# One root for both layer norms, statistics inside the scaling block, and seven experts' keys formed during the first search

### What does this kernel compute?

```python
def _layernorm(x, axis=-1, eps=1e-05):
    m = jnp.mean(x, axis=axis, keepdims=True)
    v = jnp.var(x, axis=axis, keepdims=True)
    return (x - m) / jnp.sqrt(v + eps)

def layer_norm(x, g, b):                       # LN_EPS = 1e-05
    mu = jnp.mean(x, axis=-1, keepdims=True)
    var = jnp.var(x, axis=-1, keepdims=True)
    return (x - mu) / jnp.sqrt(var + LN_EPS) * g + b

def balanced_assignment(scores):               # T = 8192 tokens, E = 8 experts
    T, E = scores.shape
    C = T // E
    taken = jnp.zeros((T,), dtype=bool)
    parts = []
    for e in range(E):
        s = jnp.where(taken, -jnp.inf, scores[:, e])
        _, idx = jax.lax.top_k(s, C)
        parts.append(idx)
        taken = taken.at[idx].set(True)
    return jnp.concatenate(parts)

def ffn(x):
    feat = x.reshape(-1, 128)
    norm = layer_norm(feat, ln_g, ln_b)
    scores = norm @ centroids.T
    sort_by_expert = balanced_assignment(scores)
    routed = feat[sort_by_expert].reshape(8, 1024, 128)
    h = layer_norm(routed, ln_g, ln_b)
    h = gelu(einsum('ecd,edf->ecf', h, w1) + b1)
    h = einsum('ecf,efd->ecd', h, w2) + b2
    return (routed + h) back in token order

x = x + attention_a(_layernorm(x))
x = x + ffn(_layernorm(x))
x = x + attention_b(_layernorm(x))
x = x + ffn(_layernorm(x))
```

### Which lines change?

The first norm leaves variance v and divides by sqrt(v + eps); the second divides by the root of v / (v + eps) + eps. The product of the two divisors is sqrt(v (1 + eps) + eps * eps), which is now taken in one step with the second norm's shift; the first norm's own root is taken beside it, and its scale and shift are formed by VectorE behind the scaling of the second group. GpSimd waits for these before it forms its two columns. The separate block is gone. At the end of the phase only expert 0's keys are formed; those of experts 1 to 7, and seven of the ten setup instructions, are run in the waits of expert 0's search.

```diff
--- before.py
+++ after.py
@@ -162,58 +162,6 @@
         sp.dma_start(dst, src).then_inc(k["b_consts"], 16)
 
 
-def statistics(nc, sem, k, tag, twice=False):
-
-
-
-    with ExitStack() as ctx:
-        def sb(name, shape, dt=F32):
-            return ctx.enter_context(nc.sbuf_tensor(f"{name}_{tag}", shape, dt))
-
-        halves = k["halves"]
-        moment = sb("moment", [P, TILES])
-        gap = sb("gap", [P, TILES])
-        gap2 = sb("gap2", [P, TILES])
-        var = sb("var", [P, TILES])
-        std = k["std_1"] if twice else sb("std", [P, TILES])
-        msum = sb("msum", [P, TILES])
-        eps = sb("eps", [P, 1])
-        step = sem(f"stat_step_{tag}")
-        var_done = sem(f"var_done_{tag}")
-        std_done = sem(f"std_done_{tag}")
-        with nc.Block() as block:
-            @block.vector
-            def _(dve):
-                link = Chain(dve, step)
-                link(dve.memset(eps[:], EPS))
-                link(dve.tensor_tensor(moment[:], halves[:, :, 2], halves[:, :, 5], ALU.add))
-                link(dve.tensor_tensor(gap[:], halves[:, :, 1], halves[:, :, 4], ALU.subtract))
-                link(dve.tensor_tensor(msum[:], halves[:, :, 1], halves[:, :, 4], ALU.add))
-                link(dve.tensor_tensor(gap2[:], gap[:], gap[:], ALU.mult))
-
-                dve.scalar_tensor_tensor(var[:], gap2[:], D / 4.0, moment[:], ALU.mult, ALU.add).then_inc(var_done, 1)
-
-                dve.wait_ge(std_done, 1)
-                link(dve.reciprocal(k["rstd"][:], std[:]))
-                link(dve.scalar_tensor_tensor(k["shift"][:], msum[:], -0.5, k["rstd"][:], ALU.mult, ALU.mult))
-                if twice:
-
-                    link(dve.tensor_tensor(gap[:], var[:], k["rstd"][:], ALU.mult))
-                    dve.tensor_tensor(var[:], gap[:], k["rstd"][:], ALU.mult).then_inc(var_done, 1)
-                    dve.wait_ge(std_done, 2)
-                    link(dve.reciprocal(gap2[:], k["std_2"][:]))
-                    link(dve.tensor_tensor(k["rstd_2"][:], k["rstd"][:], gap2[:], ALU.mult))
-                    link(dve.tensor_tensor(k["shift_2"][:], k["shift"][:], gap2[:], ALU.mult))
-
-            @block.scalar
-            def _(act):
-                act.wait_ge(step, 1)
-                for n in range(2 if twice else 1):
-                    act.wait_ge(var_done, n + 1)
-                    out = k["std_2"] if n else std
-                    act.activation(out[:], var[:], ACT.Sqrt, bias=eps[:], scale=1.0 / D).then_inc(std_done, 1)
-
-
 def attention_a(nc, sem, d, k):
 
 
@@ -714,9 +662,20 @@
         def ps(name):
             return ctx.enter_context(nc.psum_tensor(f"{name}_{tag}", [P, 512], F32))
 
-        k = {**k, "rstd_2": sb("rstd_2", [P, TILES]), "shift_2": sb("shift_2", [P, TILES]),
-             "std_1": sb("std_1", [P, TILES]), "std_2": sb("std_2", [P, TILES])}
-        statistics(nc, sem, k, tag, twice=True)
+        k = {**k, "rstd_2": sb("rstd_2", [P, TILES]), "shift_2": sb("shift_2", [P, TILES])}
+        halves = k["halves"]
+        moment = sb("moment", [P, TILES])
+        gap = sb("gap", [P, TILES])
+        gap2 = sb("gap2", [P, TILES])
+        msum = sb("msum", [P, TILES])
+        var = sb("var", [P, TILES])
+        std_1 = sb("std_1", [P, TILES])
+        std_both = sb("std_both", [P, TILES])
+        eps = sb("eps", [P, 2])
+        stat_step = sem(f"stat_step_{tag}")
+        var_done = sem(f"var_done_{tag}")
+        std_done = sem(f"std_done_{tag}")
+        first_ready = sem(f"first_scale_ready_{tag}")
         norm = [sb(f"norm{i}", [P, GROUP, WIDTH]) for i in range(NB)]
         back = sb("back", [P, TILES, 2])
         moved = sb("moved", [P, TILES])
@@ -724,8 +683,9 @@
         scores = k["scores"]
         sc_t = [sb(f"sc_t{i}", [P, P]) for i in range(2)]
         p_sct = [ps(f"p_sct{i}") for i in range(NB)]
-        flip = sb("flip", [P, E, TILES], I32)
-        key = sb("key", [P, E, TILES], I32)
+        flip = sb("flip", [P, 1, TILES], I32)
+        key = sb("key", [P, 1, TILES], I32)
+        low = sb("low", [P, 1, TILES], I32)
         p_t = [ps(f"p_t{i}") for i in range(2)]
         p_sc = [ps(f"p_sc{i}") for i in range(2)]
         norm_done = sem(f"norm_done_{tag}")
@@ -773,9 +733,10 @@
             def _(pool):
                 for b in range(NB):
                     pool.memset(norm[b][:, :, D:WIDTH], 0.0).then_inc(cleared, 1)
-                pool.tensor_scalar(moved[:], k["std_1"][:], 1.0, None, ALU.add).then_inc(back_step, 1)
+                pool.wait_ge(first_ready, 2)
+                pool.tensor_scalar(moved[:], k["rstd"][:], 1.0, None, ALU.add).then_inc(back_step, 1)
                 pool.wait_ge(back_step, 1)
-                pool.tensor_tensor(back[:, :, 0], moved[:], k["std_2"][:], ALU.mult).then_inc(back_step, 1)
+                pool.tensor_tensor(back[:, :, 0], moved[:], std_both[:], ALU.mult).then_inc(back_step, 1)
                 pool.wait_ge(back_step, 2)
                 pool.tensor_tensor(moved[:], k["shift_2"][:], back[:, :, 0], ALU.mult).then_inc(back_step, 1)
                 pool.wait_ge(back_step, 3)
@@ -791,6 +752,26 @@
 
             @block.vector
             def _(dve):
+                link = Chain(dve, stat_step)
+                dve.memset(eps[:, 0:1], EPS).then_inc(var_done, 1)
+                dve.memset(eps[:, 1:2], EPS * EPS).then_inc(var_done, 1)
+                link(dve.tensor_tensor(gap[:], halves[:, :, 1], halves[:, :, 4], ALU.subtract))
+                link(dve.tensor_tensor(gap2[:], gap[:], gap[:], ALU.mult))
+                link(dve.tensor_tensor(moment[:], halves[:, :, 2], halves[:, :, 5], ALU.add))
+
+                dve.scalar_tensor_tensor(var[:], gap2[:], D / 4.0, moment[:], ALU.mult, ALU.add).then_inc(var_done, 1)
+                link(dve.tensor_tensor(msum[:], halves[:, :, 1], halves[:, :, 4], ALU.add))
+
+                dve.wait_ge(std_done, 1)
+                link(dve.reciprocal(k["rstd_2"][:], std_both[:]))
+                link(dve.scalar_tensor_tensor(k["shift_2"][:], msum[:], -0.5, k["rstd_2"][:], ALU.mult, ALU.mult))
+
+                def first_scale():
+                    dve.wait_ge(std_done, 2)
+                    dve.reciprocal(k["rstd"][:], std_1[:]).then_inc(first_ready, 1)
+                    dve.wait_ge(first_ready, 1)
+                    dve.scalar_tensor_tensor(k["shift"][:], msum[:], -0.5, k["rstd"][:], ALU.mult, ALU.mult).then_inc(first_ready, 1)
+
                 def turn(g, b, i):
                     dve.wait_ge(stored[b], ROOM + 16 * i)
                     dve.wait_ge(turned, g + 1)
@@ -798,6 +779,8 @@
                         n = GROUP * g + j
                         dve.tensor_scalar(norm[b][:, j, 0:D], k["x"][:, at(n), :].rearrange("p a e -> p (a e)"), k["rstd_2"][:, at(n)],
                                           k["shift_2"][:, at(n)], ALU.mult, ALU.add).then_inc(norm_done, 1)
+                    if g == 1:
+                        first_scale()
                     if g >= NB:
                         place(g - NB, b)
 
@@ -812,15 +795,16 @@
 
 
                 dve.wait_ge(placed, steps + 2)
-                dve.tensor_scalar(flip[:], scores[:].bitcast(I32), 31, -2**31, ALU.arith_shift_right, ALU.bitwise_or).then_inc(kept, 1)
+                mine = scores[:, 0:1, :].bitcast(I32)
+                dve.tensor_scalar(flip[:], mine, 31, -2**31, ALU.arith_shift_right, ALU.bitwise_or).then_inc(kept, 1)
                 dve.wait_ge(kept, 1)
-                dve.tensor_tensor(key[:], scores[:].bitcast(I32), flip[:], ALU.bitwise_xor).then_inc(kept, 1)
+                dve.tensor_tensor(key[:], mine, flip[:], ALU.bitwise_xor).then_inc(kept, 1)
                 dve.wait_ge(kept, 2)
                 dve.tensor_scalar(flip[:], key[:], 16, 0xffff, ALU.arith_shift_right, ALU.bitwise_and).then_inc(kept, 1)
-                dve.tensor_scalar(scores[:].bitcast(I32), key[:], 0xffff, None, ALU.bitwise_and).then_inc(kept, 1)
+                dve.tensor_scalar(low[:], key[:], 0xffff, None, ALU.bitwise_and).then_inc(kept, 1)
                 dve.wait_ge(kept, 4)
-                dve.tensor_copy(k["high_key"][:], flip[:]).then_inc(kept, 1)
-                dve.tensor_copy(k["low_key"][:], scores[:].bitcast(I32)).then_inc(kept, 1)
+                dve.tensor_copy(k["high_key"][:, 0:1, :], flip[:]).then_inc(kept, 1)
+                dve.tensor_copy(k["low_key"][:, 0:1, :], low[:]).then_inc(kept, 1)
 
             @block.tensor
             def _(pe):
@@ -863,6 +847,9 @@
             @block.scalar
             def _(act):
                 act.wait_ge(k["norm_consts"], 16 * 3)
+                act.wait_ge(var_done, 3)
+                act.activation(std_both[:], var[:], ACT.Sqrt, bias=eps[:, 1:2], scale=(1.0 + EPS) / D).then_inc(std_done, 1)
+                act.activation(std_1[:], var[:], ACT.Sqrt, bias=eps[:, 0:1], scale=1.0 / D).then_inc(std_done, 1)
 
                 def turn(g, b, i):
                     act.wait_ge(turned, g + NB + 1)
@@ -942,6 +929,8 @@
```

(40 more changed lines are left out.)

### Where does the old version spend its time?

The page is one execution under the profiler, slowest core; times in us unless marked ns, Lnnn a source line. Parts: engine busy times, 40 slices in busy tenths (PEclk is TensorE's granted clock), DMA queues, the critical chain, the costliest instruction groups (busy, mean ns, idle before and its releaser), DMA issues. The chain is left out here.

```text
span 1326.4 us, 34010 instructions
## 1 busy us (share of the span) xinstructions
PE 1122.2 (85%) x11612; PEld 734.3 (55%) x11612; DVE 878.6 (66%) x2747; ACT 677.6 (51%) x1452; POOL 775.3 (58%) x829
## 2 busy tenths in 40 slices
PE   4999999999999996647998994869999635999996
PEld 1444444444444443434776773759998324677674
DVE  7677777777777775777788602765556768777720
ACT  3777766777776764401433453575555400343353
POOL 2878887877888785102555674645554102466675
PEclk8999999999999998856999997879999755999998
DMA  8000000000000000410221223200000410122221
GB/s 193 2 1 0 0 0 0 0 0 0 0 0 0 0 1 2 144 33 21 60 58 56 79 72 95 59 1 0 0 0 0 135 42 19 47 61 61 61 84 40
DMA packets 55851, 47.32 MB, mean 36 GB/s; under 512 B 13142, under 2 KB 47190, under 8 KB 55772
## 3 DMA queue, kind: packets, MB, share of 16 engines
q1 hardware_dynamic: 44748, 27.92, 7.6%
q0 software_dynamic: 8192, 17.84, 4.8%
q10 hardware_dynamic: 2832, 0.54, 0.3%
HBM read 28.44 MB, written 17.83 MB: 35 GB/s over the span
## 5 line engine op out<-in xcount | busy, mean ns | idle before, releaser
L349 POOL TENSOR_TENSOR patt_aa<-patt_aa,causal_aa 128x512 f32<-128x512 f32 x256 | 319.3, 1274 | 73.4 <-DVE patt_aa L528 71.5
L528 DVE TENSOR_TENSOR patt_aa<-p_second_aa,first_aa 128x512 f32<-128x512 f32 x384 | 247.5, 686 | 133.9 <-ACT first_aa L424 130.5
L424 ACT ACTIVATE first_aa<-p_first_aa 128x512 f32<-128x512 f32 x384 | 208.6, 596 | 135.9 <-PE p_first_aa L627 132.1
L627 PE MATMUL p_second_aa<-q_t_aa,k_t_aa 32*128 32x512 f32 x768 | 234.8, 641 | 0.0
L627 PE MATMUL p_first_aa<-q_t_aa,k_t_aa 32*128 32x512 f32 x768 | 217.1, 641 | 15.1 <-ACT first_aa L424 14.8
L1423 POOL DMA_INDIRECT rows_e<-norm_rows,index_e x128 | 124.5, 973 | 163.7 <-DVE index_e L1119 126.5
L646 PEld LDWEIGHTS p_z_aa<-patt_aa,v_aa 128*32 128x32 f32 x3072 | 72.2, 109 | 147.5 <-issue 79.6
L1386 ACT ACTIVATE hid_e<-p_h_e,b_e 128x512 f32<-128x512 f32 x128 | 88.6, 692 | 116.3 <-PE p_h_e L1255 116.3
L1255 PE MATMUL p_h_e<-rows_t_e,w_e 128*128 128x512 f32 x256 | 144.5, 675 | 0.1
L1340 PE MATMUL p_cnt_e<-reach_e,ones_e 128*128 128x120 bf16 x896 | 84.6, 250 | 69.7 <-DVE reach_e L1183 69.5
L1376 ACT ACTIVATE rows_t_e<-p_t_e,bias,gain 128x512 f32<-128x512 f32 x32 | 24.9, 779 | 210.7 <-PE p_t_e L1246 210.7
(11 more groups left out here) (260 smaller groups left out, 2065.4 us busy)
## 6 DMA issues: line engine op xcount, KB each, us to landing
norm_rows<-norm_n SPq DMA_DIRECT2D x32, 288.0 KB, 2.8
w_e<-L_ffn_w SPq DMA_DIRECT2D x32, 256.0 KB
x<-L_attn_a_x SPq DMA_DIRECT2D x8, 512.0 KB, 5.4
x<-ffn_rows SPq DMA_DIRECT2D x7, 512.0 KB, 6.8
rows_e<-norm_rows,index_e POOLq DMA_INDIRECT x128, 2.6
ffn_rows<-yb_e,index_e POOLq DMA_INDIRECT x64
out<-yb_e,index_e POOLq DMA_INDIRECT x64
x<-ffn_rows SPq DMA_DIRECT2D x2, 256.0 KB, 3.2
```

The costliest lines, as they stand in the source:

```text
L349: pool.tensor_tensor(patt[n % LAG][:, b, :, :], patt[n % LAG][:, b, :, :], causal[:, None, :].broadcast_to([P, 4, P]), ALU.mult).then_inc( ...
L424: act.activation(first[n % 2][:, b, :], p_first[b][:], ACT.Identity).then_inc(first_copied, 1)
L528: dve.tensor_tensor(patt[n % LAG][:, b, :, :].rearrange("p h q -> p (h q)"), p_second[(2 * n + b) % ROOMS][:], first[n % 2][:, b, :], ALU. ...
L627: pe.matmul(out[:], k_t[par][rows, half, keys * P:(keys + 1) * P], q_t[par][rows, half, :, queries * P:(queries + 1) * P], start=True, sto ...
```

### How fast was the old version?

| | |
|---|---|
| median of 3 runs | 1326.44 us (1326.17 to 1327.94) |
| the profiled execution: its own time, its span | 1329.28 us, 1326.4 us |
| mean granted TensorE clock | 0.914 of full speed |
| PE busy | 1122.2 us (85%) |
| DVE busy | 878.6 us (66%) |
| POOL busy | 775.3 us (58%) |
| ACT busy | 677.6 us (51%) |

### Faster or slower?

The edit hardly moved the run time (-0.28%).

The changed kernel takes 1323.82 us (median of 11 runs, 1319.98 to 1326.97) where the kernel before takes 1327.38 us (11 runs, 1326.17 to 1328.4): ratio 0.9972, 95% interval 0.9962 to 0.9982. The profiled execution has a span of 1322.0 us against 1326.4 us.

What follows compares the result with a forecast made beforehand. One short serial chain at a time, with barriers between phases, was taken to bound the kernel; 3.4 + 2.5 - 1.25 - 0.2, about 4.4 us per layer, twice 8.9 us, gave 1317.5 us, range 1313.5 to 1322.

Steps and rivals of the forecast that it cites:

- First step: Start of the normalising phase: the first scaling starts at about 528.2 us instead of 531.58, removing 3.4 us per layer.
- Second step: Scaling: first store about 3.1 us later, group 4 waits until about 7.5 us; net loss 1 us layer 0, 1.5 layer 1.
- some more: Scaling: an unsized addition to the net loss if TensorE's clock rises later through the gap.
- Third step: Keys and setup before the first search: 5.15 us from first key operation to first masked key becomes 2.6; 2.5 saved.
- Fourth step: First search: moved pieces of 0.2 to 0.8 us per pass fit VectorE's 0.82 us waits; up to 0.3 us spill per layer.
- The sum: Per layer 3.4 + 2.5 - 1.25 - 0.2 = about 4.4 us gained, twice 8.9 us, giving 1317.5 us.
- The rival: Normalising: starved TensorE stays at 1.2 GHz, some 4 us more per layer, pieces exceed waits; about 1327 us; same 0.09, slower 0.03.

### Why was the prediction right in its direction and wrong in its size?

**Main cause.** The change has two halves, and only one of them pays. With the keys and the setup alone the kernel took 1322.34 us (ratio 0.9960, 0.9945 to 0.9974), with the merged statistics alone 1326.01 us (ratio 0.9994, 0.9984 to 1.0004). The statistics do start the scaling 3.4 us earlier in each layer, but the stretch from the first scaling to the first key operation grew from 25.36 to 27.71 us in layer 0 and from 24.67 to 27.69 us in layer 1. The reason is the order inside the new block: the first norm's scale is formed behind the second group, GpSimd's two columns need it, and the store of a group needs the columns. The first store was issued 5.0 us after the first scaling instead of 1.7 us, and VectorE stood still for 2.21 us at the fifth group, which needs the first buffer again. That this is the cause, and not the scale's own time on VectorE, two runs show. Without the columns' copies, so without the data for the second norm's input, the stretch took 24.13 and 25.60 us and the kernel 1316.68 us. With the scale formed ahead of the first group and all work kept, the wait was 0.17 and 0.52 us and the kernel took 1317.54 us (ratio 0.9922, 0.9905 to 0.9938).

**First step: 3.4 us are removed per layer at the front.** Right. Start of the phase to first scaling went from 5.94 to 2.54 us and from 7.19 to 3.81 us.

**Second step: the columns are late, and the fifth group waits until about 7.5 us behind the first scaling, at a net loss of 1 us in layer 0 and 1.5 us in layer 1.** The first part is right: the wait ended at 7.47 us. The loss was 2.35 us in layer 0 and 3.02 us in layer 1, and this is the step that failed. The prediction set the new wait off against 2.38 us for which VectorE had idled at that place before, and for the next instruction that holds: the first eviction of scores came 0.55 us (layer 0) and 1.43 us (layer 1) later behind the first scaling than before. What it left out is TensorE. VectorE's old idleness was a wait for TensorE, which was busy with groups already scaled; while VectorE stands still, TensorE runs out of them. TensorE stood still for 1.96 us in layer 0 and 1.73 us in layer 1, so VectorE had both idle times, 2.21 us for the store and then 1.08 and 0.40 us behind TensorE. By the third eviction the loss was 1.86 and 2.71 us, and a second wait for a store towards the end of the phase (0.41 and 0.45 us) brought it to 2.35 and 3.02 us.

That this hangs on TensorE's supply, and not on VectorE's wait as such, the kernel with the keys' half alone shows: in its layer 1 VectorE waited 1.29 us for a store at the fifth group, but only until 5.79 us behind the first scaling. TensorE stood still for 0.16 us, and the stretch took 24.23 us, no more than before the change.

**The clock, named in the prediction only as "some more".** TensorE had risen to its higher level (2.4 GHz) when it ran dry: four transposes took 0.66 us. After the 1.96 us without work they took 1.12 us, its 1.2 GHz, and 0.60 us again only 3.6 us later. In the trace of the kernel before the clock rises once in each of these phases and stays. The Trainium skill, page "TensorE: Matmul & The Clock Gate", section "HAM oscillation — how this bites in real kernels", describes waits for a DMA between bursts of matmuls that let the clock fall, so that the next burst starts cold. The trace agrees as to the cold start (0.66, then 1.12 us); the waits of the page's example, about 3 to 5 us, are longer than the 1.96 us measured here. With 11 extra matmuls put into the standstill the transposes behind it took 0.60 us, and the stretch was 1.0 us shorter in layer 0 but 0.16 us in layer 1, where these matmuls began at the lower level and ran over. The fall is thus a part of the loss in layer 0; how much it costs in layer 1 stays open.

When the clock first rises is not set by the change alone, and it moves these stretches by some tenths of a microsecond and more: with the keys' half alone, where the scaling is as before the change, they took 24.69 and 24.23 us. Against these the loss in the scaling is 3.0 and 3.5 us.

**Third step: 2.5 us saved per layer on keys and setup.** Right, and a little low: 5.15 us became 2.36 us, 2.8 us saved.

**Fourth step: the moved pieces fit into the waits of the first search, with up to 0.3 us of spill.** Half right. The pieces did fit: VectorE still idled 0.20 us or more ahead of every count of the first seven but one. (The prediction took 0.82 us of room ahead of each count, which is the first count's; before the change the others had 0.61 to 0.76 us, and the 0.61 us ahead of the fifth is what was used up.) Yet the search took 0.50 us more in each layer, about 0.07 us in each of the first seven passes. It is not the work itself, which fitted. The extra instructions leave a semaphore that the count then waits for besides TensorE's, and it starts 0.11 us instead of 0.04 us behind TensorE's last matmul (see the last section). The sum had 0.2 us, so 0.6 us are missing here over both layers.

**The sum.** Forecast 8.9 us, measured 3.6 us by the medians and 4.4 us between the two profiled executions. Against these 4.4 us, 2.9 us is the loss in the scaling that was taken too small (5.4 instead of 2.5 us) and 0.6 us the search, the keys gave 0.6 us back, and 1.6 us lie in phases with unchanged instructions, which the sum took to be equal.

**The rival** of the prediction was that late stores starve TensorE so that it stays at 1.2 GHz through most of the phase, about 4 us more per layer, that the moved pieces exceed the waits, and that all gain is eaten. It came true in part: TensorE did starve and fall back, but for some 3.5 us only, the loss was 1.4 and 1.5 us per layer above the sum's, and the pieces fitted. The sum itself had no term for TensorE's standstill.

### What carries over to other kernels?

When a result is moved behind other work because its first reader "has time", follow it to its last one: here a scale went to GpSimd, from there into a store, and from the store into the reuse of a buffer four groups on. Idle time of an engine that waits for another is room for a new wait only as long as the other engine still has work: here a wait that ended 5.79 us behind the first scaling lengthened nothing in its profile, and one that ended at about 7.5 us cost 1.9 and 2.7 us by the third eviction. So ask what the other engine will have left to do meanwhile. If a chain of several microseconds through a DMA hangs on an instruction of half a microsecond, run that instruction first: here the scale put back ahead of the first group made the phase shorter in both layers, by 2.8 and 1.1 us.

### What did the runs show of the hardware?

Behind standstills of 1.96 us (layer 0) and 1.73 us (layer 1) TensorE's clock was found at its lower level, or fell to it within the next transposes: four of them took 0.66 us ahead of the standstill, then 1.12 and 1.06 us in layer 0, and 0.83 and 1.06 us in layer 1. With the merged statistics alone TensorE stood still for 1.55 us in layer 0; there the next four transposes still took 0.66 us, and only those behind them 1.06 us. So the lower level was found in the first transposes behind the standstill, or one group later.

In layer 1 the root is preceded by a load of ScalarE's table, with the variance as its releaser; attention b, just ahead of it, uses the exponential. ScalarE's timeline of the changed kernel:

```profile
1030.27 1.28 ACT L851 ACT_TABLE_LOAD   x1 [4.22 <-DVE var_n L762]
1031.57 0.35 ACT L851 ACTIVATE std_both_n<-var_n,eps_n 128x64 f32<-128x64 f32 x1
```

It is the whole difference between 2.54 and 3.81 us at the front of the two layers, and both kernels have it. The Trainium skill, page "ScalarE: Activation LUTs", section "What ACT_TABLE_LOAD costs", gives about 1283 ns for the load; the trace agrees. To this the page adds a drain of about 1380 ns; here the root starts 0.02 us behind the load's end and the two fronts differ by 1.27 us in all, so no such drain lay on this path.

A pass of the first search took 2.38 us instead of 2.31 us although VectorE finished its moved piece early and idled ahead of the count (0.27 us in the second pass, 0.76 us before the change). TensorE is not later for it. Its counting in the second pass and VectorE's count behind it, before the change and after it:

```profile
565.16 0.98 PE L1340 MATMUL p_cnt_e<-reach_e,ones_e 128*128 128x120 bf16 x8 [1.33 <-DVE reach_e L1183]
566.18 0.28 DVE L1193 TENSOR_REDUCE count_e<-p_cnt_e 128x15 f32<-128x120 f32 x1 [0.76 <-PE p_cnt_e L1340]
```

```profile
561.41 0.98 PE L1347 MATMUL p_cnt_e<-reach_e,ones_e 128*128 128x120 bf16 x8 [1.40 <-DVE reach_e L1190]
562.50 0.28 DVE L1200 TENSOR_REDUCE count_e<-p_cnt_e 128x15 f32<-128x120 f32 x1 [0.27 <-PE p_cnt_e L1347]
```

The count starts 0.04 us behind TensorE's end before the change and 0.11 us after it. In the changed kernel the last moved piece of each of the first seven passes leaves a wait for its own semaphore, so the count waits for two, and the program has one more instruction on VectorE that does nothing but wait. The trace has these at the line ahead of the count, first before the change, then after it (count, duration in ns, first and last start in us):

```profile
L1192 DVEq EVENT_SEMAPHORE  x12: 21/21/21, 585.8 to 1224.1; - x12
```

```profile
L1199 DVEq EVENT_SEMAPHORE  x26: 21/21/21, 560.1 to 1219.3; - x26
```

These are 14 more, seven for each of the two first searches. The eighth pass, whose moved pieces leave no such wait, has none and is no longer than before. No run took the second semaphore away.

Phases that no kernel here changed differ between profiles by more than the effects looked for: attention b took 211.60 us before the change, 212.05 us after it, 213.36 us without the columns' copies, 209.68 us with the first norm's scale formed ahead of the first group and 209.55 us with the keys' half alone. In the search of expert 2 of layer 1 TensorE's clock rose later in the changed kernel, and one count came 0.6 us later for it. Such shifts make single profiles good for stretches and only medians good for totals; what sets attention b's length was not looked into.
